# Attention and retention scores of a decoder layer computed one sequence at a time on half of TensorE's columns

**Profile.** The page is one execution under the profiler, slowest core; times in us unless marked ns, Lnnn a source line. Parts: engine busy times, 40 slices in busy tenths (PEclk is TensorE's granted clock), DMA queues, the critical chain, the costliest instruction groups (busy, mean ns, idle before and its releaser), DMA issues.

```text
span 551.3 us, 13946 instructions
## 1 busy us (share of the span) xinstructions
PE 530.3 (96%) x4123; PEld 498.2 (90%) x4123; DVE 462.0 (84%) x1846; ACT 440.8 (80%) x1395; POOL 322.2 (58%) x592
## 2 busy tenths in 40 slices
PE   7999999999999999999999999999999999999980
PEld 5789999999999999999999999999999999987870
DVE  4689898888888888888889888888889889864696
ACT  5587788888888888888888888888878887764497
POOL 1156566566666666556566666565655666671386
PEclk9999999999999999999999999999999999999995
DMA  5111111110111111111110111110101010100034
GB/s 200 40 32 56 40 40 30 39 30 18 38 38 38 38 38 38 38 38 29 38 31 17 38 38 29 38 48 29 49 23 48 21 40 11 39 2 2 11 144 153
DMA packets 21636, 23.49 MB, mean 43 GB/s; under 512 B 2401, under 2 KB 19426, under 8 KB 21474
## 3 DMA queue, kind: packets, MB, share of 16 engines
q1 hardware_dynamic: 21602, 23.08, 13.7%
HBM read 18.88 MB, written 4.19 MB: 42 GB/s over the span
## 4 chain that ended last, share of the span: by engine, by line
PE 89%; ACT 4%; DVE 3%; DMA 1%; POOL 1%; issue 1%; SPq 0%; POOLq 0%; DVEq 0%
PE gate_banks L407 14%; PE bank L401 8%; PE bank L402 8%; PE bank L403 8%; PE bank L684 5%; PE bank L650 5%; PE gate_banks L667 4%; PE banks L576 3%; PE banks L535 3%; PE banks L543 3%; PE banks L583 3%; PE bank L702 3%; PE banks L694 3%; PE banks L550 3%; PE bank L412 3%; PE bank L514 2%
## 5 line engine op out<-in xcount | busy, mean ns | idle before, releaser
L407 PE MATMUL gate_banks<-state,gate_u 128*128 128x64 f32 x768 | 101.4, 266 | 0.5 <-DVE state L2112 0.3
L407 PEld LDWEIGHTS gate_banks<-state,gate_u 128*128 128x128 f32 x768 | 97.3, 191 | 3.4 <-DVE state L2112 1.1
L2889 POOL TENSOR_TENSOR x_lo<-x1T,x_hi 128x256 fp32r<-128x256 f32 x32 | 23.6, 737 | 40.4 <-ACT x1T L1351 35.8
L1954 DVE TENSOR_SCALAR x<-bank,mv,rstd 128x128 f32<-128x128 f32 x128 | 44.1, 401 | 1.8 <-POOL rstd L2877 0.9
L401 PE MATMUL bank<-sw_hi,x_lo 128*128 128x512 f32 x96 | 41.1, 428 | 0.4 <-ACT feat L1432 0.4
L2901 POOL TENSOR_TENSOR x_lo<-x2T_all,x_hi 128x256 fp32r<-128x256 f32 x32 | 23.6, 736 | 29.3 <-ACT x_hi L1381 28.3
L401 PE MATMUL bank<-n_hi,sw_lo 128*128 128x256 f32 x128 | 39.1, 305 | 0.0
L402 PE MATMUL bank<-sw_lo,x_hi 128*128 128x512 f32 x96 | 37.9, 394 | 0.0
L403 PE MATMUL bank<-sw_hi,x_hi 128*128 128x512 f32 x96 | 37.7, 393 | 0.0
L403 PE MATMUL bank<-n_hi,sw_hi 128*128 128x256 f32 x128 | 35.8, 280 | 0.0
L402 PE MATMUL bank<-n_lo,sw_hi 128*128 128x256 f32 x128 | 35.7, 279 | 0.0
(11 more groups left out here) (219 smaller groups left out, 1977.2 us busy)
## 6 DMA issues: line engine op xcount, KB each, us to landing
xT<-x_cols SPq DMA_DIRECT2D x32, 128.0 KB, 2.2
x_attn<-x_rows SPq DMA_DIRECT2D x32, 128.0 KB, 2.0
x_mlp<-x_rows SPq DMA_DIRECT2D x32, 128.0 KB, 2.1
ctxT<-ctx_cols SPq DMA_DIRECT2D x32, 128.0 KB, 2.0
out<-x_all SPq DMA_DIRECT2D x14, 256.0 KB, 2.0
wts<-weights SPq DMA_DIRECT2D x1, 1285.0 KB, 7.5
out<-x_all SPq DMA_DIRECT2D x4, 128.0 KB, 1.7
con<-consts SPq DMA_DIRECT2D x1, 320.0 KB, 4.9
```

The source lines that it names most:

```text
L407: return pe.matmul(gate(g, k), gate_u[:, g, :], state[:], start=False, stop=True, skip_group_check=True)
L1954: ins = dve.tensor_scalar(dst[:, t, :], src[t] if isinstance(src, list) else src[:, t, :], mv[n][:, t, 0:1], rstd[n][:, t:t + 1], ALU.subt ...
L2889: pool.tensor_tensor(x1_lo[:], x1T[:], x1_hi[:].bitcast(F32), ALU.subtract).then_inc(x1lo_p, 1)
```

**Starting point.**

- median of three runs: 554.77 us (552.9 to 557.71)
- profiled execution: 553.09 us, its span 551.3 us
- TensorE busy in the span: 530.3 us (96%)
- VectorE, ScalarE, GpSimd busy: 84%, 80%, 58%
- from 100 to 400 us: TensorE 100%, VectorE 88%, ScalarE 84%, granted clock 1.00
- the same stage in the next block: 299.74 and 314.75 us: 15.0 us a block

**Task.**

```python
# attention (2 heads of 64, 128 random features); phi is exp of a projection
for each sequence: carry S_kv += k_t v_t^T, s_k += k_t          # causal
    out_t = (phi(q_t) . S_kv) / (phi(q_t) . s_k + eps)
h = layernorm(x + out @ Wo);  x1 = layernorm(x + relu(h @ W1 + b1) @ W2 + b2)

# retention: queries from x1, keys and values from ctx
qh = xpos(x1 @ Wq);  kh = xpos(ctx @ Wk);  vh = ctx @ Wv
scores = einsum('bld,bmd->blm', qh, kh) * decay_mask             # causal, 64 x 64
x2 = layernorm(x1 + scores @ vh)

# recurrence over the first axis (128 steps), then the output
c = sigmoid(xt @ wf.T + c @ uf.T + bf) * c + sigmoid(xt @ wi.T + c @ ui.T + bi) * tanh(xt @ wc.T + c @ uc.T + bc)
h = tanh(x2 @ wo.T + c_final @ uo.T + bo);  result = layernorm(x2 + h)
```

**Modification.** The products for the attention scores and the retention scores are made for one sequence of 64 tokens each: stationary and moving operands have 64 columns, and the result of the second sequence goes to the upper 64 partitions at the same columns. The two masking operations read each score twice, beside a mask that is zero off the diagonal blocks; what they write keeps its size. The state product enters three units directly instead of one. VectorE scales 13 tiles of the output instead of 10 and makes one scale bias for two units, and its two rounding operations come later. One semaphore of the recurrence's first step, and a few waits that others imply, are gone. The orders of the first and last blocks are new on all engines; the order of TensorE's loop is the same.

```diff
-ON_DVE = [0, 1] + [n % 2 for n in range(len(UNITS) - 4)] + [1, 1]
+ON_DVE = [n % 2 for n in range(len(UNITS) - 4)] + [1, 2, 1, 2]
+BY_DVE = [14, 16]
+BY_POOL = [n for n in range(len(UNITS) - 1) if n not in BY_DVE]
...
+        def both(of, n):
+            return of.rearrange("p (j n) -> p j n", j=n).unsqueeze(2).broadcast_to([P, n, 2, SEQ])
...
+        def masked(table, n):
+            return c(table).rearrange("p (s n) -> p s n", s=2).unsqueeze(1).broadcast_to([P, n, 2, SEQ])
...
             def attention_scores0(b):
                 pe.wait_ge(featT0_a, b + 1)
                 for h in range(HEADS):
-                    at = (0 * HEADS + h) * P
-                    mm = pe.matmul(ASC[:, at:at + P], featT[:, 0, (HEADS + h) * P:(HEADS + h + 1) * P],
-                                   featT[:, 0, h * P:(h + 1) * P], start=True, stop=True)
+                    at = (0 * HEADS + h) * SEQ
+                    for half in HALVES:
+                        mm = pe.matmul(ASC[half, at:at + SEQ], featT[:, 0, (HEADS + h) * P:(HEADS + h + 1) * P][:, half],
+                                       featT[:, 0, h * P:(h + 1) * P][:, half], start=True, stop=True)
...
             def retention_scores(b):
...
-                    mm = pe.matmul(RSC[:, r], kT[:, r], qT[:, r], start=True, stop=True)
+                    for half in HALVES:
+                        mm = pe.matmul(RSC[half, t * SEQ:(t + 1) * SEQ], kT[:, r][:, half], qT[:, r][:, half],
+                                       start=True, stop=True)
...
+            tokens1()
             out_bias_row()
-            tokens1()
-            state_direct()
+            state_direct0()
+            state_direct1()
+            state_direct2()
             state_sum()
...
-            for n in range(1, 5):
+            for n in range(3, 5):
                 state_part(n)
...
             def mask_scores(b):
                 dve.wait_ge(asc1_mm, b + 1)
-                dve.tensor_tensor(attn_w[:].rearrange("p t (h n) -> p (t h) n", h=HEADS),
-                                  ASC[:].rearrange("p (j n) -> p j n", j=T * HEADS),
-                                  c("causal").unsqueeze(1).broadcast_to([P, T * HEADS, P]), ALU.mult).then_inc(aw_v, 1)
+                dve.tensor_tensor(attn_w[:].rearrange("p t (h s n) -> p (t h) s n", h=HEADS, s=2),
+                                  both(ASC[:, 0:T * HEADS * SEQ], T * HEADS), masked("causal", T * HEADS), ALU.mult).then_inc(aw_v, 1)
...
             def decay_scores(b):
                 dve.wait_ge(rsc_mm, b + 1)
-                dve.tensor_tensor(ret_w[:], RSC[:, 0:BT].rearrange("p (t n) -> p t n", t=T),
-                                  c("decay").unsqueeze(1).broadcast_to([P, T, P]), ALU.mult).then_inc(rw_v, 1)
+                dve.tensor_tensor(ret_w[:].rearrange("p t (s n) -> p t s n", s=2),
+                                  both(RSC[:, 0:T * SEQ], T), masked("decay", T), ALU.mult).then_inc(rw_v, 1)
...
             def cell_state0(b):
-                dve.wait_ge(cell_in0_v, b + 1)
                 dve.wait_ge(cell_keep0_v, b + 1)
```

More of the change, by code:

```diff
@@ L379, in store @@
                     sp.wait_ge(f_o, sum(1 for m in ON_DVE[:n + 1] if m))
-                sp.wait_ge(f_oa, n + 1)
+                sp.wait_ge(f_oa, sum(1 for m, u in zip(ON_DVE[:n + 1], UNITS) if m < u[1]))
                 at = t0 % GT * D
@@ L469, in tokens1 @@
             def tokens1():
+                pe.wait_ge(bo_in, 16)
                 tokens(1)
+                pe.matmul(tiles(OUT_Z[1], 1), ones_row[:], each_tile(bo_row[:], 1), start=False, stop=False, skip_group_check=True)
             def tokens2():
+                pe.wait_ge(bo_in, 16)
                 tokens(2)
+                pe.matmul(tiles(OUT_Z[2], 2), ones_row[:], each_tile(bo_row[:], 2), start=False, stop=False, skip_group_check=True)
             def tokens3():
@@ L488, in out_bias_row, with state_direct0, state_direct1, state_direct2 @@
                 pe.matmul(bank[2][:, 0:D], ones_row[:], bo_row[:], start=True, stop=False)
-            def state_direct():
+            def state_direct0():
                 pe.wait_ge(state3_v, NB)
                 pe.matmul(tiles(OUT_Z[0], 0), state2[:].rearrange("p a b -> p (a b)"), each_tile(out_u[:], 0),
+                          start=False, stop=True, skip_group_check=True).then_inc(f_z, 1)
+            def state_direct1():
+                pe.matmul(tiles(OUT_Z[1], 1), state2[:].rearrange("p a b -> p (a b)"), each_tile(out_u[:], 1),
+                          start=False, stop=True, skip_group_check=True).then_inc(f_z, 1)
+            def state_direct2():
+                pe.matmul(tiles(OUT_Z[2], 2), state2[:].rearrange("p a b -> p (a b)"), each_tile(out_u[:], 2),
                           start=False, stop=True, skip_group_check=True).then_inc(f_z, 1)
@@ L541, in attention_scores1 @@
                 for h in range(HEADS):
-                    at = (1 * HEADS + h) * P
-                    mm = pe.matmul(ASC[:, at:at + P], featT[:, 1, (HEADS + h) * P:(HEADS + h + 1) * P],
-                                   featT[:, 1, h * P:(h + 1) * P], start=True, stop=True)
+                    at = (1 * HEADS + h) * SEQ
+                    for half in HALVES:
+                        mm = pe.matmul(ASC[half, at:at + SEQ], featT[:, 1, (HEADS + h) * P:(HEADS + h + 1) * P][:, half],
+                                       featT[:, 1, h * P:(h + 1) * P][:, half], start=True, stop=True)
                 mm.then_inc(asc1_mm, 1)
@@ L864, in _ @@
             second_layer1(2)
+            pe.wait_ge(bias1_v, 5)
+            turn_features0(4)
+            retention_scores(1)
             turn_u(3)
[L866 removed]
             turn_features1(4)
[L868 removed]
             step1_cand(0)
+            step1_gates(0)
+            retention_output(1)
             pe.wait_ge(nlo_v, 4)
             retained_values(2)
[L872 to L873 removed]
+            keys(2)
+            pe.wait_ge(featT1_a, 5)
+            first_layer0(3)
             attention_scores0(4)
             attention_scores1(4)
[L876 to L877 removed]
             step2_cand(0)
             step2_gates(0)
+            pe.wait_ge(k_a, 3)
+            project_vqk0(5)
             attend0(4)
+            pe.wait_ge(rv_a, 3)
             attend1(4)
             turn_x1(2)
[L883 to L884 removed]
+            first_layer1(3)
             pe.wait_ge(x2_v, 2)
@@ L1605, in _ @@
             features1_q(4)
-            x_high(5)
             tanh_in0(0)
             features1_k(4)
+            tanh_forget0(0)
             tanh_cand0(0)
-            tanh_forget0(0)
+            ctx_high(2)
             n_high(3)
+            x_high(5)
+            keep_features1(4)
+            tanh_in1(0)
+            tanh_cand1(0)
             keep_features0(4)
-            keep_features1(4)
-            tanh_cand1(0)
-            keep_rv(2)
-            tanh_in1(0)
             tanh_forget1(0)
             keep_keys(2)
+            relu01(3)
+            keep_rv(2)
             tanh_in2(0)
+            ctx_high(3)
             tanh_cand2(0)
             tanh_forget2(0)
+            keep_x1T(2)
             x1_high(2)
-            relu01(3)
-            keep_x1T(2)
+            squares0(5)
+            relu23(3)
+            tanh_cand3(0)
             keep_values0(5)
-            squares0(5)
-            tanh_cand3(0)
-            relu23(3)
             x2_high(1)
+            tanh_in3(0)
             keep_x2T(1)
-            ctx_high(3)
-            tanh_in3(0)
             tanh_forget3(0)
+            keep_values1(5)
+            squares1(5)
             features0_q(5)
-            squares1(5)
-            keep_values1(5)
             features0_k(5)
+            features1_q(5)
             tanh_cand0(1)
-            features1_q(5)
             tanh_in0(1)
@@ L1731, in _ @@
             x2_high(25)
+            keep_x2T(25)
+            keep_values1(29)
+            tanh_cand3(24)
             tanh_in3(24)
-            tanh_cand3(24)
+            tanh_forget3(24)
             squares1(29)
-            tanh_forget3(24)
-            keep_values1(29)
-            ctx_high(27)
             features0_q(29)
-            n_high(28)
+            features0_k(29)
             features1_q(29)
-            features0_k(29)
             features1_k(29)
-            x_high(30)
             tanh_cand0(25)
             tanh_in0(25)
+            n_high(28)
             tanh_forget0(25)
+            x_high(30)
+            keep_features0(29)
             keep_features1(29)
-            keep_features0(29)
-            relu01(28)
+            keep_keys(27)
+            tanh_cand1(25)
             tanh_in1(25)
-            tanh_cand1(25)
             tanh_forget1(25)
             keep_rv(27)
-            keep_keys(27)
             x1_high(27)
-            tanh_cand2(25)
+            squares0(30)
+            relu01(28)
             tanh_in2(25)
             tanh_forget2(25)
+            tanh_cand2(25)
             keep_x1T(27)
-            squares0(30)
```

(163 more changed lines are left out.)

596 lines of the change are left out of this document (294 added, 302 removed).

**Effect.** The edit cost 0.63% of the run time.

The changed kernel takes 558.33 us (median) against 554.98 us of the kernel before in the same comparison: the ratio is 1.0063, with a 95% interval of 1.0044 to 1.0082. It is slower by 0.6%; the forecast was 548 us. Of sixteen executions of each kernel one took far longer (748.88 and 598.98 us), and the ratio leaves these two out. The profiled execution of the changed kernel took 557.32 us.

A forecast was written before the change was run, and what follows sets the result against it. The prediction took TensorE to bound the kernel in the block loop. From 554.8 us it took off 5 us for the loop and 1.5 us for the output part, about 548 us, with a range of 536 to 567.

The forecast's parts named there:

- TensorE bounds the loop: Block loop: TensorE has no idle time, VectorE 88% and ScalarE 84% busy, so a block costs its TensorE instructions.
- Two halves run side by side, and a record lasts half as long, so 0.67 us are saved in a block: Score products in the loop: records last about 55 ns; attention falls from 0.89 to 0.45 us, retention from 0.45 to 0.22.
- A visit to half columns costs 0.2 to 0.3 us, 0.5 us for the two in a block: TensorE's loop: changing the array's shape costs this, charged from a one-row product taking 0.19 us more than two full records.
- the 5 us for the loop: Block loop: 0.17 us a block left after the visits, times 32 blocks, about 5 us saved.
- 1.5 us from the output part: Kernel end: first units skip the rounded sum; most of ScalarE's 1.88 us wait not won, as VectorE is busy; 1.5 us saved.
- The reordered first and last blocks I leave at zero: First and last blocks: the new order was put at zero us.
- The strongest way to a slower kernel: Loop scores: halves run one after another, 24 x 55 ns = 1.3 us as before, visits add 16 us; about 570 us.

**Why the prediction was wrong.**

The prediction added up 5 us won in the loop, 1.5 us won in the output part, and nothing for the new order of the first and last blocks. The main cause of the measured slowdown is that new order. With full 128-column scores, and both new orders, the kernel took 557.4 us; with the old orders and the same output part it took 554.3 us. The new first blocks alone brought 556.3 us, the new last blocks alone 556.5 us.

The costs do not simply add. With the half-column products on top of both new orders the kernel took 558.3 us, 1.0 us more; but alone, in the old order and with the old output part, they cost 2.1 us (557.2 against 555.1 us), most of it outside the loop. The half-column products and the new output part were not run together in the old order, so it is not shown that the old order would have saved 3 us with the halves in place.

- **TensorE bounds the loop: right.** It has no idle time from 100 to 400 us in either kernel, and a block takes what its TensorE instructions take from start to start: 15.02 us before, 15.04 us after.
- **Two halves run side by side, and a record lasts half as long, so 0.67 us are saved in a block: right in kind, too large.** Eight half-column records in the middle of a visit (a stretch of half-column products between full-width ones) take 0.28 us, 35 ns each, where the prediction counted 27.5 ns (half of 55). At that pace the 24 records of a block take 0.85 us, against 1.34 us for the 12 full ones, so 0.49 us are saved. Fewer moving columns alone would not have done it: the recurrence's products, with 64 moving columns on the whole array, take 101 ns a record in the kernel before, hardly less than the 111 ns of those with 128. The Trainium skill ("TensorEngine Tiling (Array Packing)", "Key Properties") says that different tiles can load weights and multiply in parallel; this trace agrees, since 35 ns a record is under a third of the 111 ns of a full record, which has twice the columns.
- **A visit to half columns costs 0.2 to 0.3 us, 0.5 us for the two in a block: right, with some luck.** The prediction took the price from a product on one row, another shape of the array. The net of the loop is 0.02 us slower and the records save 0.49 us, so by difference two visits cost 0.51 us. It shows in the neighbours: the stages ahead of and behind the scores, unchanged in themselves, take 0.36 us longer together; the first and last records of a visit make up the rest. With one more visit in each block of the loop and the same products, the kernel took 566.9 us and a block 15.38 instead of 15.04 us, 0.34 us for that visit. The Trainium skill ("TensorEngine Tiling (Array Packing)", "Key Properties") says that a change of the tiling mode, unlike a change of tile, drains TensorE; the rows fit this and give a price, but they do not show what the engine does in that time.
- **So the 5 us for the loop: this term failed, as a small difference of two larger ones.** 0.67 - 0.50 became 0.49 - 0.51, a loss of about 0.4 us over the 21 blocks of the loop. This is about half of the 10.3 us between forecast and measurement. But a loop that gains nothing leaves the kernel as it was; it does not make it slower.
- **1.5 us from the output part: too large.** From the last state of the recurrence to the end it takes 35.85 instead of 37.08 us, but the bias row of the third unit, put ahead of a recurrence step, delays the last state by 0.66 us. Alone the new output part took 554.3 us against 555.1 us, ratio 0.9983 (0.9963 to 1.0003), so the gain is not clear of noise.
- **"The reordered first and last blocks I leave at zero": this is the step that turned a gain into a loss.** No reason was given for the zero, and it measured 3.1 us. In these blocks TensorE waits for VectorE's results, so the order decides. With full scores, behind the loop, TensorE's waits sum to 8.3 us with the new orders and 6.7 us with the old ones, and the states of the recurrence fall 1.5 us further behind those of the kernel with the old orders. Ahead of the loop they fall 1.6 us behind with full scores and 1.1 us in the changed kernel, of which up to 0.5 us can be the start-up. One step behind the loop is traced: the new load order issues a load of the attention's input rows 0.9 us later, and VectorE and then TensorE wait 0.5 us for it.
- **The strongest way to a slower kernel (570 us, the halves one after another): not what happened.** One after another the records were put at 55 ns each; they take 35 ns, so the halves do run side by side.

Put together from traces that both start at half pace, the changed kernel against the one with the new output part alone: 1.1 us in the first blocks, 0.3 us in the loop and 1.6 us in the last ones. With 0.66 us for the bias row, less 1.2 us in the output part, that is 2.5 us against the kernel before, the difference of the two profiled executions (557.32 and 553.09 us) less the 1.75 us of the start-up pace. The medians lie 3.35 us apart, and the clock can account for most of the rest: five executions of the changed kernel had a mean granted clock of 0.98 to 0.985 and took 559.6 to 562.7 us, while ten had 0.989 or more and a median of 557.7 us, 2.7 us above the kernel before.

Whether the half-column products cost anything on top of the new orders is open: 558.3 against 557.4 us by the medians, with intervals that overlap, 557.7 against 557.2 us over the executions with a mean granted clock of 0.989 or more, and 0.06 us the other way by the traces.

What stays open: which single move in the new lists makes the lag was not tried, and most of the lag in the first blocks is not traced to lines. With the half-column scores in the old order the same load of the attention's rows landed 3.6 us after its issue instead of 2.1 us, and VectorE waited 1.6 us for it; why it landed late was not settled.

**What to carry to other kernels.**

Charge a change of the array's shape by the visit, here 0.25 to 0.34 us each, and look for it in the stages at the edges; short products in half columns pay only where many stand together. Each half-column record saved about 20 ns here (0.49 us over 24), so a visit pays from some 13 records on, an estimate from these two numbers: the attention scores, 16 records in a visit, gained 0.07 us a block, and the retention scores, 8 records, lost 0.09 us. Where the bounding engine waits for the others, as in the first and last blocks here, a new order can cost 3 us, so it must not be set to zero without a reason; the order of the loads is part of it. When a gain is the difference of two terms of about equal size, forecast no change for it.

**What the runs showed of the hardware.**

The pace of TensorE in the start-up differs between executions, with the same instructions up to there. The first 512-column products of before started 0.23 us apart (7.13, 7.37, 7.60 us), those of the changed kernel 0.43 us apart, until about 11 us in the span:

```profile
6.51 1.22 PE L407 MATMUL gate_banks<-warm 128*128 128x512 f32 x2
7.53 0.63 PE L411 MATMUL bank<-sw_hi,x_lo 128*128 128x512 f32 x1
7.96 0.63 PE L412 MATMUL bank<-sw_lo,x_hi 128*128 128x512 f32 x1
8.39 0.63 PE L413 MATMUL bank<-sw_hi,x_hi 128*128 128x512 f32 x1
```

The granted clock of this stretch is printed as 1.00 for both profiles, but that is no measurement: the clock records of the traces begin at 4.6 us for the kernel before and at 11.2 us for the changed kernel, and 1.00 is printed wherever there is no record. In the six traces with a half-pace start the products reach full pace where the record begins, at 10.2 to 12.4 us; in the other two it begins at 4.6 and 4.8 us, ahead of these products. The half pace is that of the lower level of the clock: the pair of 512-column products on the first row above takes 1.02 us to the next start, as much as such a pair takes further below at a recorded clock of 0.5 (515.46 to 516.48 us), and 0.56 us in the start-up of before.

At the other end the granted clock can fall ahead of the output part. In the profiled execution of the kernel with the new first blocks alone (length, busy PE, PEld, DVE, ACT, POOL, granted clock, DMA share, GB/s; then two rows of TensorE's timeline):

```profile
505.00:515.00 10.00, 10.00 (x62) 7.79 (x61) 2.40 (x11) 3.87 (x14) 1.07 (x2) 1.00 0.00 1
515.00:520.00 5.00, 5.00 (x18) 4.05 (x18) 1.25 (x6) 0.93 (x4) 0.00 (x0) 0.54 0.00 0
520.00:525.00 5.00, 5.00 (x14) 3.38 (x14) 1.67 (x8) 1.32 (x3) 0.00 (x0) 0.50 0.00 0
525.00:530.00 5.00, 5.00 (x37) 4.75 (x37) 4.07 (x21) 2.60 (x6) 3.33 (x11) 0.94 0.08 26
...
515.46 1.22 PE L407 MATMUL bank<-warm 128*128 128x512 f32 x2
516.48 1.38 PE L417 MATMUL gate_banks<-state,gate_u 128*128 128x64 f32 x6
```

The clock is at the lower of its two levels, 1.2 GHz, for about 10 us, although the rows have TensorE busy all the time before. In that execution it took 39.5 us from the last state to the end, instead of the 35.8 us of the changed kernel's profile, and 560.13 us in all. The profile of the kernel with one more visit to half columns in each block shows the same fall, from 523.6 to 533.9 us, and its mean granted clock is 0.98 as well. Among the executions whose clock is on record, a mean of 0.985 or less stands in 13 of 65 of the kernels with the new output part (the one of 748.88 us left out) and in 1 of 64 of those with the old one. The new output part leaves out two products that only keep TensorE busy and has products on one row in their stead; whether that is the cause was not tried.
